# Two gated cross-attention layers: one pass of the second projection over all keys, norm sums from the adds, codes turned as 16-bit words, new orders

## The chip, the cores and the metric

The kernel runs on the 8 cores of one Trainium2 chip. Each core takes 4 of the 32 batches; no core talks to another, and every core loads all weights. The metric is the device time in microseconds of the slowest core. In what follows PE is TensorE, DVE VectorE, ACT ScalarE, POOL GpSimd and SP the engine that only issues DMAs.

## What is computed

```python
x = x + tanh(g_xattn[0]) * att0(layernorm(x), ctx)      # softmax(x ctx^T) ctx
x = x + tanh(g_ffn[0])   * lora_mixture(layernorm(x))   # 8 heads of rank 16, scaled by a router's softmax
x = x + tanh(g_xattn[1]) * att1(layernorm(x), ctx, Wq, bq, Wk, bk)
x = x + tanh(g_ffn[1])   * ffn(layernorm(x))            # gate, up, silu, down, on quantised values

# att1: softmax((x Wq^T + bq)(ctx Wk^T + bk)^T / sqrt(1024)) ctx
# ffn:  xb = bf16(x); q = round(xb*inv / s), s = max|xb*inv| / 127; gate and up = (q @ w.T) * s * s_w
#       inter = bf16(clip(silu(gate) * up)), quantised in the same way, then w_down
```

x and ctx are (32, 128, 1024) in float32; 128 tokens and 128 keys per batch, 512 keys per core.

## The kernel before

A core works on 128x1024 tiles of x, one for each batch, that stay in `xs`. The second attention is rewritten: instead of projecting x, the kernel projects the keys twice, first K^T = Wk ctx^T + bk (`kT`), then G = Wq^T K^T (`gT`), and the scores are layernorm(x) G plus a bias row (`key_bias`). To keep float32 accuracy at one pass per product, each operand is split into a high part (float32r, written by ACT) and a low remainder (DVE's subtraction), and three products are summed: high by high, high by low, low by high (L563, L564, L565).

The projections are 24 chunks. Chunks 0 to 7 give 128 rows of K^T each, for all 512 keys; chunks 8 to 15 give G for the keys of batches 0 and 1 ("pair 0"), chunks 16 to 23 for batches 2 and 3. The second and third group load and split the same 8 weight chunks. A chunk has 8 units (`project.N`, N = 8 chunk + k), each of three matmuls, in one of the two PSUM banks of `kg`. A chunk's weights go through three buffers: SP loads 512 KB (`load_chunk`, L291), ACT copies the high part (`weights`, L438, which waits for the chunk two before it), DVE subtracts (L742). SP's load of chunk i waits for the split of chunk i-3.

All other work is cut into named steps for each batch, and the dictionary `SCHEDULE` writes out the order of the steps on PE, DVE, ACT and POOL by hand; every engine runs its list strictly in order, waiting for semaphores. For batch b:

- `stats1`, `norm1`, `turn1` (eight 128x128 transposes by PE, copied by ACT, L460), `scores0`, `turn_probs0`, `pv0` (six matmuls; the step on DVE adds into x, L826): attention 1.
- `stats2`, `norm2`, `turn2`, `low`, `route`, `turn_low`, `lora` (L859 adds): the mixture.
- `stats3`, `norm3`, `turn3`, `scores1`, `turn_probs1`, `pv1` (L881 adds): attention 2.
- `stats4`, `var4`, `norm4`, `codes` (DVE multiplies by `inv_up`, POOL by `inv_gate`, L384), `scale_u`, `scale_g` (row maxima, L912, then ACT rounds), `turn_u`, `turn_g`, `gate`, `up` (L700), `silu`, `scale_i`, `turn_inter`, `down` (L720, L953): the feed-forward.

Statistics 1 to 3 are two `bn_stats` (L789) and an aggregation (L791) on DVE; statistics 4 use the sum that the add gives and a square on ACT (L489). Reciprocal roots come from POOL (L356). Rounded codes are float32; adding 1.5*2^23 rounds them, the float32 word is turned in two halves, and the ACT copy subtracts the constant. Up's codes are turned in the same two banks as gate's, so gate's turn waits for up's copy. The scores of attention 2 sit in `double[0]` for batches 0 to 2 and in `kg` for batch 3. Batch 3's codes reuse the room of batch 0's.

SP's loads are in a fixed order: halves of chunk 0 between the eight blocks of ctx^T, chunk 1, x of batch 0, chunk 2, ctx, biases, a group of four small rows on one semaphore (two gates, router bias, `inv_inter`) that ACT's `small` waits for, and so on; five broadcast rows of scales follow chunk 17 and wait for the last score product of attention 1. POOL issues the three feed-forward weights.

## Time and profile before

| | us |
|---|---|
| median of 3 runs | 219.8 |
| lowest, highest | 218.78, 220.86 |
| span of the profiled execution, slowest core (core 1) | 222.5 |
| spans of the eight cores | 209.4 to 222.5 |
| median core of die 0, die 1 | 218.2, 215.7 |

The profile is of one execution and of its slowest core; the span runs from that core's first to its last instruction, and is 2.7 us more than the median of the runs. Busy times count overlapping matmuls once; starts of neighbouring matmuls tell what one costs, better than their durations, since they are pipelined. Times in the rows are us from the span's start, those called mean are ns.

### The profile page before, as it was taken

The numbers are of one execution on the slowest core, as the hardware profiler recorded it, in microseconds if no ns is written. First come the engines' busy times: TensorE is split into PE (matmuls) and PEld (weight loads), VectorE is DVE, ScalarE is ACT, GpSimd is POOL, SyncE is SP. The second block draws the span as 40 slices with busy tenths as digits, with TensorE's granted clock in tenths as the row PEclk, the third lists the DMA queues.
The fourth block names the chain that finished last, engine by engine and source line by source line (L and its number), as shares of the span: only waits on it lengthen the run. The fifth ranks groups of instructions, "written<-read, shape, count | busy, mean of one in ns | idle before, by whom it ended". The sixth has DMA issues, their size and how long they took to land.

```text
span 222.5 us, 2969 instructions; the slowest of 8 cores (209.4 to 222.5 us)
## 1 busy us (share of the span) xinstructions
PE 180.5 (81%) x1132; PEld 151.7 (68%) x1132; DVE 151.5 (68%) x277; ACT 95.5 (43%) x169; POOL 55.5 (25%) x48
## 2 busy tenths in 40 slices
PE   0496389999999899999999980079999987888871
PEld 0375278888887689899999970079996975444430
DVE  0675069378889768687584730098967986999875
ACT  2660067531345335435434300244575537678430
POOL 1001024400304100423020020014003520887491
PEclk9999859999999999999999996559999999999998
DMA  5997979360203120234898999973200000020025
GB/s 118 299 320 208 248 241 306 123 269 1 94 3 115 75 81 25 94 99 133 121 230 179 275 129 195 245 179 101 94 3 0 0 3 0 1 94 0 4 95 189
DMA packets 12447, 27.77 MB, mean 125 GB/s; under 512 B 1680, under 2 KB 4752, under 8 KB 12432
## 3 DMA queue, kind: packets, MB, share of 16 engines
q1 hardware_dynamic: 9824, 24.43, 35.5%
q0 software_dynamic: 2608, 3.15, 10.5%
q8 instruction: 9, 0.15, 0.3%
q14 instruction: 6, 0.05, 0.1%
HBM read 28.62 MB, written 2.10 MB: 138 GB/s over the span
## 4 chain that ended last, share of the span: by engine, by line
PE 34%; DVE 24%; DMA 20%; ACT 7%; issue 6%; SPq 5%; POOL 2%; DVEq 0%; POOLq 0%; ACTq 0%
DMA w_raw<-in_w_chunks_dram 13%; DMA ii_bc<-in_inv_inter_dram 7%; DVE w_parts L742 6%; PE kg L563 6%; PE kg L564 6%; PE kg L565 6%; PE single L589 3%; PE double L571 3%; ACT w_parts L438 3%; DVE sm L912 3%; DVE stats L789 2%; SPq L304 2%; DVE xn L797 2%; DVE ffn_tiles L909 2%; DVE ffn_tiles L921 2%
## 5 line engine op out<-in xcount | busy, mean ns | idle before, releaser
L563 PE MATMUL kg<-kT_parts,w_parts 128*128 128x256 f32 x128 | 38.6, 302 | 13.7 <-DVE w_parts L742 13.7
L742 DVE TENSOR_TENSOR w_parts<-w_raw,w_parts 128x1024 fp32r<-128x1024 f32 x23 | 31.2, 1358 | 25.9 <-ACT w_parts L438 25.8
L356 POOL TENSOR_TENSOR rstd<-var_eps,minus_half 128x1 f32<-128x1 f32 x16 | 11.8, 739 | 122.6 <-DVE var_eps L792 97.2
L564 PE MATMUL kg<-kT_parts,w_parts 128*128 128x256 f32 x128 | 36.5, 285 | 0.0
L565 PE MATMUL kg<-kT_parts,w_parts 128*128 128x256 f32 x128 | 36.5, 285 | 0.0
L563 PEld LDWEIGHTS kg<-kT_parts,w_parts 128*128 128x128 f32 x128 | 24.8, 194 | 14.5 <-DVE w_parts L742 14.1
L563 PE MATMUL kg<-ctxT_parts,w_parts 128*128 128x512 f32 x64 | 27.3, 426 | 8.7 <-DVE ctxT_parts L753 8.7
L438 ACT ACTIVATE w_parts<-w_raw 128x1024 fp32r<-128x1024 f32 x23 | 24.3, 1057 | 16.8 <-DMA w_raw<-in_w_chunks_dram 16.8
L564 PE MATMUL kg<-ctxT_parts,w_parts 128*128 128x512 f32 x64 | 25.9, 404 | 0.0
L565 PE MATMUL kg<-ctxT_parts,w_parts 128*128 128x512 f32 x64 | 25.8, 402 | 0.0
L564 PEld LDWEIGHTS kg<-kT_parts,w_parts 128*128 128x128 f32 x128 | 24.8, 194 | 0.3
L565 PEld LDWEIGHTS kg<-kT_parts,w_parts 128*128 128x128 f32 x128 | 24.8, 194 | 0.0
L563 PEld LDWEIGHTS kg<-ctxT_parts,w_parts 128*128 128x128 f32 x64 | 12.5, 196 | 12.0 <-issue 8.7
L362 POOL TENSOR_TENSOR ctx_parts<-ctx_raw,ctx_parts 128x1024 fp32r<-128x1024 f32 x4 | 10.8, 2691 | 26.4 <-ACT ctx_parts L431 26.4
L789 DVE BATCH_NORM_STATS2 stats<-xs 128x6 f32<-128x512 f32 x24 | 15.4, 682 | 1.7 <-DMA xs<-in_x_dram 1.6
L460 ACT ACTIVATE xT<-double 128x512 f32<-128x512 f32 x16 | 8.7, 594 | 15.5 <-PE double L571 15.5
L565 PEld LDWEIGHTS kg<-ctxT_parts,w_parts 128*128 128x128 f32 x64 | 12.6, 197 | 2.8
L453 ACT ACTIVATE gT<-kg 128x256 f32<-128x256 f32 x16 | 6.2, 385 | 18.9 <-PE kg L565 18.9
L564 PEld LDWEIGHTS kg<-ctxT_parts,w_parts 128*128 128x128 f32 x64 | 12.6, 197 | 2.1
L589 PE MATMUL single<-ctxT_raw,xT 128*128 128x128 f32 x64 | 9.6, 314 | 4.5 <-ACT xT L460 4.5
L589 PEld LDWEIGHTS single<-ctxT_raw,xT 128*128 128x128 f32 x64 | 9.2, 226 | 5.1 <-ACT xT L460 4.9
L797 DVE TENSOR_SCALAR xn<-xs,mv,rstd 128x1024 f32<-128x1024 f32 x12 | 11.5, 961 | 1.6 <-POOL rstd L356 1.6
(151 smaller groups left out, 356.4 us busy)
## 6 DMA issues: line engine op xcount, KB each, us to landing
w_raw<-in_w_chunks_dram SPq DMA_DIRECT2D x23, 512.0 KB, 5.6
ctxT_raw<-in_ctx_T_dram SPq DMA_DIRECT2D x8, 256.0 KB, 8.3
xs<-in_x_dram SPq DMA_DIRECT2D x4, 512.0 KB, 9.8
ctx_raw<-in_ctx_dram SPq DMA_DIRECT2D x4, 512.0 KB, 9.5
...
wuT<-in_w_up_T_dram POOLq DMA_DIRECT2D x1, 1024.0 KB, 19.5
...
```

Of the source, the lines that this page charges most:

```text
L356: nc.gpsimd.tensor_tensor(rstd[:, b, n:n + 1], var_eps[:, b, n:n + 1], minus_half[:, :], ALU.pow).then_inc(ln_rstd[n].sem, 1)
L362: nc.gpsimd.tensor_tensor(ctx_parts[b][:, 1, :], ctx_raw[:, b % 2, :], ctx_parts[b][:, 0, :].bitcast(F32), ALU.subtract).then_inc(ctx_lo_d ...
L438: nc.scalar.activation(w_hi[:, i % 2, :, :].rearrange("p k m -> p (k m)"), w_raw[:, i % RAW, :], ACT.Copy).then_inc(w_hi_done.sem, 1)
L460: nc.scalar.activation(xT[:, b % 2, 4 * h:4 * h + 4, :].rearrange("p k t -> p (k t)"), banks(b, h), ACT.Copy).then_inc(copied[name].sem, 1)
L563: nc.tensor.matmul(bank, w_hi[:, i % 2, k, :], of_hi, start=(k == 0), stop=False)
L564: nc.tensor.matmul(bank, w_hi[:, i % 2, k, :], of_lo, start=False, stop=False)
L565: ins = nc.tensor.matmul(bank, w_lo[:, i % 2, k, :], of_hi, start=False, stop=(k == KD - 1))
L571: ins = nc.tensor.transpose(bank[:, k * P:(k + 1) * P], src[:, (4 * h + k) * P:(4 * h + k + 1) * P], ident[:, :])
L589: ins = nc.tensor.matmul(single[b % 2][:, 0:P], xT[:, b % 2, k, :], ctxT_raw[:, k, b * P:(b + 1) * P], start=(k == 0), stop=(k == KD - 1))
L742: nc.vector.tensor_tensor(w_lo[:, i % 2, :, :].rearrange("p k m -> p (k m)"), w_raw[:, i % RAW, :], w_hi[:, i % 2, :, :].rearrange("p k m ...
L789: ins = nc.vector.bn_stats(stats[:, b, n, 6 * h:6 * h + 6], xs[:, b, h * HALF:(h + 1) * HALF])
L797: nc.vector.tensor_scalar(dst, xs[:, b, :], mv[:, b, n, 0:1], rstd[:, b, n:n + 1], ALU.subtract, ALU.mult).then_inc(ready.sem, 1)
```

## The change

- The second projection is 8 chunks (8 to 15) of 512 columns; 16 chunks in all. Their matmuls have the form of the first eight.
- Statistics 2 and 3 are made like 4: the add on DVE gives the sum of x (for x2 the add becomes a scalar_tensor_tensor, to have one), `mean` scales it, `squares` on ACT sums the squared deviations, `variance` finishes. All of them share one buffer of squares.
- The rounding constant gets 2^14 added, so the code's low 16 bits hold it as an integer plus 2^14. PE transposes these words (stride 2) by a 16-bit identity into one bank, up's into bank 1 and gate's into bank 0; one ACT copy of 1024 words reads them as int16.
- Score banks of attention 2 alternate between `double[0]` and `kg`; feed-forward banks alternate between two pairs; batch 3's codes have a room of their own, and batch 1's lie where the weight chunks were.
- Every broadcast row and every feed-forward weight has its own semaphore; `inv_inter` leaves the small group.
- All four orders are new, and SP's order is a list too.

```diff
     "tensor": """
-project.0-2 project.8-11 project.3-5 project.12 project.6 turn1.0 project.7 project.13-14 scores0.0 project.15-22
...
-turn_g.2 gate.2 turn_u.3 up.2 turn_g.3 gate.3 up.3 turn_inter.1 down.1 turn_inter.2 down.2 turn_inter.3 down.3
+project.0 turn1.0 project.1-4 scores0.0 project.5-13 turn1.1 project.14-15 turn_probs0.0 scores0.1 project.16 pv0.0
+project.17-24 turn2.0 project.25-29 low.0 project.30-33 turn_low.0 project.34-39 lora.0 project.40-44 turn_probs0.1
+project.45 turn1.2 project.46-47 pv0.1 project.48-53 scores0.2 project.54-61 turn2.1 turn_probs0.2 project.62-63 low.1
+project.64-71 turn_low.1 pv0.2 project.72 lora.1 project.73-77 turn1.3 project.78-80 scores0.3 project.81-82 turn2.2
+project.83-85 low.2 turn_probs0.3 project.86-90 turn_low.2 project.91-93 lora.2 project.94-100 pv0.3 project.101-114
+turn2.3 project.115-117 low.3 project.118-124 turn_low.3 project.125-126 turn3.0 project.127 turn3.1 scores1.0 lora.3
+turn_probs1.0 scores1.1 pv1.0 turn3.2 turn_probs1.1 scores1.2 pv1.1 turn3.3 turn_probs1.2 scores1.3 pv1.2 turn_u.0
+turn_probs1.3 up.0 turn_g.0 pv1.3 gate.0 turn_g.1 gate.1 turn_u.1 up.1 turn_inter.0 down.0 turn_inter.1 turn_g.2
+down.1 turn_u.2 gate.2 turn_g.3 up.2 gate.3 turn_u.3 up.3 turn_inter.2 down.2 turn_inter.3 down.3
     "vector": """
...
+weights.11 low.2 route.2 turn_low.2 weights.12 norm3.0 lora.2 mean3.2 turn_probs0.3 weights.13 var3.2 pv0.3 mean2.3
+var2.3 norm2.3 weights.14-15 norm3.1 halve.0 low.3 route.3 turn_low.3 norm3.2 scores1.0 lora.3 turn_probs1.0 mean3.3
+scores1.1 var3.3 pv1.0 mean4.0 norm3.3 var4.0 turn_probs1.1 norm4.0 codes.0 scores1.2 pv1.1 mean4.1 scale_u.0 var4.1
+turn_probs1.2 scores1.3 norm4.1 scale_g.0 pv1.2 mean4.2 turn_probs1.3 codes.1 var4.2 scale_g.1 norm4.2 pv1.3 scale_u.1
+gate.0 scale_g.2 silu.0 mean4.3 gate.1 scale_i.0 codes.2 silu.1 var4.3 down.0 scale_i.1 norm4.3 scale_u.2 down.1
+scale_g.3 gate.2 codes.3 scale_u.3 silu.2 gate.3 scale_i.2 silu.3 scale_i.3 down.2-3
...
     "gpsimd": """
...
+var1.0-1 ctx.0 var2.0 ctx.1 var1.2-3 ctx.2 var2.1 ctx.3 var2.2 load_ffn.0 var3.0-1 var2.3 load_ffn.2 load_ffn.1
+var3.2-3 var4.0 codes.0 var4.1 codes.1 var4.2 codes.2 gate.0 silu.0 gate.1 silu.1 var4.3 codes.3 down.0 gate.2 silu.2
+gate.3 silu.3 down.1-2
+""",
+    "sync": """
+x.0 first.0 ctxT.0 first.1 ctxT.1-4 w.1 ctxT.5-7 small.0 x.1 bias.0 w.2 ctx.0 w.3 up.0 ctx.1 x.2 ctx.2 down.0 w.4-5
+x.3 w.6-7 ctx.3 w.8 ii.0 w.9-13 row.0 w.14 row.1 w.15 row.2-4 store.0-7
 """}
...
-ROUND = 1.5 * 2.0 ** 23
+BIAS16 = 2.0 ** 14
+ROUND = 1.5 * 2.0 ** 23 + BIAS16
...
-    CHUNKS = KD + PAIRS * KD
+    CHUNKS = 2 * KD
...
+            def squares(n):
+                def square(b):
+                    act.wait_ge(mean_done[n].sem, mean_done[n].at(b))
+                    if last_squares:
+                        act.wait_ge(last_squares[0].sem, last_squares[0].at(last_squares[1]))
+                    last_squares[:] = [squares_done[n], b]
+                    nc.scalar.activation(deviations[:, :], xs[:, b, :], ACT.Square, bias=neg_mean[:, b, n:n + 1],
+                                         accum_out=sq_sum[:, b, n:n + 1]).then_inc(squares_done[n].sem, 1)
...
-            def codes_T(name, dst):
+            def codes_T(name, dst, h):
                 def copy(b):
...
+                    act.wait_ge(turned[name].sem, turned[name].at(b))
+                    nc.scalar.activation(dst[b].rearrange("p k t -> p (k t)"), ffn_bank[b][h].bitcast(I16), ACT.Identity,
+                                         bias=-BIAS16).then_inc(copied[name].sem, 1)
...
+                bank = kg[:, i % 2, :]
+                of_hi, of_lo = (ctxT_hi[:, k, :], ctxT_lo[:, k, :]) if i < KD else (kT_hi[:, k, :], kT_lo[:, k, :])
...
+                    if b == 0:
+                        pe.wait_ge(ctxT_loaded[k], 16)
                     ins = nc.tensor.matmul(single[b % 2][:, 0:P], xT[:, b % 2, k, :], ctxT_raw[:, k, b * P:(b + 1) * P],
...
-                elif b < NB - 1:
-                    pe.wait_ge(x3_done.sem, x3_done.at(b - 1))
-
-                pe.wait_ge(gT_done.sem, gT_done.at(KD * (b // 2 + 1) - 1))
+                elif b >= 2:
+                    pe.wait_ge(x3_done.sem, x3_done.at(b - 2))
+
+                pe.wait_ge(gT_done.sem, gT_done.at(KD - 1))
...
+            def turn_bits(src, n, bank, ev):
+                out16 = bank.bitcast(BF16)
+                for k in range(n):
+                    ins = nc.tensor.transpose(out16[:, k * P:(k + 1) * P], src[:, k * P:(k + 1) * P], ident16[:, :])
+                ins.then_inc(ev.sem, 1)
...
-                nc.vector.tensor_tensor(xs[:, b, :], double[b % 2][:, :, :].rearrange("p h n -> p (h n)"), xs[:, b, :],
-                                        ALU.add).then_inc(x2_done.sem, 1)
...
+                nc.vector.scalar_tensor_tensor(xs[:, b, :], double[b % 2][:, :, :].rearrange("p h n -> p (h n)"), 1.0, xs[:, b, :],
+                                               ALU.mult, ALU.add, accum_out=x_sum[:, b, 2:3]).then_inc(x2_done.sem, 1)
...
+            def halve(_):
+                v.wait_ge(row_loaded[3], 16)
+                nc.vector.tensor_scalar(swu_bc, swu_bc, 0.5, None, ALU.mult).then_inc(swu_halved, 1)
```

## Rows read from the trace of the kernel before

**Rows 1.** The page: its span, busy times of the engines, granted clock in 40 slices.
```profile
span 222.5 us, 2969 instructions; the slowest of 8 cores (209.4 to 222.5 us)
...
PE 180.5 (81%) x1132; PEld 151.7 (68%) x1132; DVE 151.5 (68%) x277; ACT 95.5 (43%) x169; POOL 55.5 (25%) x48
...
PEclk9999859999999999999999996559999999999998
```

**Rows 2.** PE in order of time, 0 to 60: start, duration, line, tiles, count, wait.
```profile
8.69 0.76 PE L563 MATMUL kg<-ctxT_parts,w_parts 128*128 128x512 f32 x1 [8.69 <-DVE ctxT_parts L753]
...
13.45 0.39 PE L565 MATMUL kg<-ctxT_parts,w_parts 128*128 128x512 f32 x1
...
18.92 0.39 PE L565 MATMUL kg<-ctxT_parts,w_parts 128*128 128x512 f32 x1
...
28.74 3.78 PE L589 MATMUL single<-ctxT_raw,xT 128*128 128x128 f32 x16 [4.50 <-ACT xT L460]
```

**Rows 3.** Who waited for whom: total us, times, longest.
```profile
ACT gates L423 <- DMA ii_bc<-in_inv_inter_dram: 12.1, 1, 12.1
```

**Rows 4.** PE in order of time, second projection.
```profile
114.77 0.28 PE L563 MATMUL kg<-kT_parts,w_parts 128*128 128x256 f32 x1
...
117.17 0.28 PE L565 MATMUL kg<-kT_parts,w_parts 128*128 128x256 f32 x1
...
145.88 0.58 PE L563 MATMUL kg<-kT_parts,w_parts 128*128 128x256 f32 x1 [13.43 <-DVE w_parts L742]
...
175.57 0.28 PE L565 MATMUL kg<-kT_parts,w_parts 128*128 128x256 f32 x1
```

**Rows 5.** The chain that ended last, in order of time: start, us, what.
```profile
45.55 1.78 PE single L589 x16
...
102.32 0.87 PE double L571 x8
...
104.62 1.86 PE single L622 x16
...
115.05 28.44 DMA w_raw<-in_w_chunks_dram
```

**Rows 6.** DVE in order of time: one row of the start, then the tail.
```profile
17.44 1.28 DVE L789 BATCH_NORM_STATS2 stats<-xs 128x6 f32<-128x512 f32 x2 [1.59 <-DMA xs<-in_x_dram]
...
173.24 2.65 DVE L797 TENSOR_SCALAR xn<-xs,mv,rstd 128x1024 f32<-128x1024 f32 x1
...
195.32 1.12 DVE L909 TENSOR_SCALAR ffn_tiles<-xs,sm,rstd 128x1024 bf16<-128x1024 f32 x1
...
196.47 1.23 DVE L921 TENSOR_TENSOR ffn_tiles<-ffn_tiles,ctxT_raw 128x1024 f32<-128x1024 bf16 x1
...
197.73 1.22 DVE L912 TENSOR_REDUCE sm<-ffn_tiles 128x1 f32<-128x1024 f32 x1
...
199.25 0.73 DVE L933 SCALAR_TENSOR_TENSOR ffn_tiles<-single,sm,ctxT_raw 128x512 f32<-128x512 f32 x1
...
219.39 0.69 DVE L959 TENSOR_TENSOR xs<-xs,ffn_tiles 128x512 f32<-128x512 f32 x1
```

**Rows 7.** Groups by line and form: count, busy us, mean ns, idle before.
```profile
L742 DVE TENSOR_TENSOR w_parts<-w_raw,w_parts 128x1024 fp32r<-128x1024 f32 x23 | 31.2, 1358 | 25.9 <-ACT w_parts L438 25.8
...
L438 ACT ACTIVATE w_parts<-w_raw 128x1024 fp32r<-128x1024 f32 x23 | 24.3, 1057 | 16.8 <-DMA w_raw<-in_w_chunks_dram 16.8
...
L356 POOL TENSOR_TENSOR rstd<-var_eps,minus_half 128x1 f32<-128x1 f32 x16 | 11.8, 739 | 122.6 <-DVE var_eps L792 97.2 <-DVE var_eps L895 25.4
...
L789 DVE BATCH_NORM_STATS2 stats<-xs 128x6 f32<-128x512 f32 x24 | 15.4, 682 | 1.7 <-DMA xs<-in_x_dram 1.6
...
L489 ACT ACTIVATE deviations<-xs,sm 128x1024 bf16<-128x1024 f32 x4 | 4.6, 1147 | 3.6 <-DVE sm L890 3.6
...
L881 DVE SCALAR_TENSOR_TENSOR xs<-double,sm,xs 128x1024 f32<-128x1024 f32 x3 | 3.8, 1279 | 0.5 <-PE double L603 0.5
```

**Rows 8.** POOL in order of time, the code product of batch 1.
```profile
172.14 3.20 POOL L384 TENSOR_TENSOR ffn_tiles<-ffn_tiles,ctxT_raw 128x1024 f32<-128x1024 bf16 x1 [0.63 <-DVE ffn_tiles L909]
```

More of the change, by code:

```diff
@@ L31 @@
-project.96-99 low.2 project.100-106 turn2.3 project.107-113 low.3 project.114-122 turn_low.2 turn_low.3 project.123-125
-turn3.0 project.126-127 lora.2 project.128 lora.3 scores1.0 project.129-133 turn_probs1.0 project.134-138 pv1.0
-project.139-146 turn3.1 project.147-156 scores1.1 project.157-159 turn3.2 project.160-168 turn_probs1.1 turn_u.0
-project.169-170 pv1.1 project.171-174 turn_g.0 project.175-177 gate.0 project.178-181 up.0 project.182-191 turn3.3
-scores1.2 scores1.3 turn_probs1.2 turn_u.1 turn_probs1.3 pv1.2 pv1.3 turn_inter.0 down.0 turn_g.1 gate.1 turn_u.2 up.1
@@ L44 @@
-weights.12 stats2.3 weights.13 low.2 norm2.3 weights.14 route.2 norm3.0 stats3.1 weights.15 low.3 route.3 norm3.1
-turn_low.2 turn_low.3 weights.16 lora.2 weights.17 scores1.0 stats3.2 turn_probs1.0 lora.3 weights.18 stats3.3 pv1.0
-stats4.0 weights.19 norm3.2 var4.0 norm4.0 weights.20 codes.0 scale_u.0 scores1.1 weights.21 scale_g.0 turn_probs1.1
-weights.22 pv1.1 stats4.1 weights.23 var4.1 gate.0 norm4.1 codes.1 norm3.3 scale_u.1 silu.0 scale_g.1 scores1.2
-scale_i.0 scores1.3 turn_probs1.2 turn_probs1.3 pv1.2 stats4.2 pv1.3 var4.2 stats4.3 norm4.2 codes.2 var4.3 scale_u.2
@@ L49 @@
-down.0 scale_g.2 norm4.3 codes.3 scale_u.3 gate.1 scale_g.3 gate.2 silu.1 silu.2 scale_i.1 gate.3 scale_i.2 silu.3
-down.1 scale_i.3 down.2 down.3
+stats1.0 ctxT.0 norm1.0 ctxT.1-4 weights.1 ctxT.5-7 stats1.1 small.0 norm1.1 weights.2 scores0.0 project.7
+turn_probs0.0 weights.3 project.15 pv0.0 mean2.0 scores0.1 var2.0 norm2.0 stats1.2 weights.4 project.23 split_up.0
+norm1.2 low.0 route.0 turn_low.0 weights.5 project.31 lora.0 weights.6 stats1.3 project.39 turn_probs0.1 mean3.0
+weights.7 project.47 pv0.1 mean2.1 var2.1 scores0.2 norm2.1 weights.8 project.55 low.1 norm1.3 var3.0 project.63
@@ L61 @@
-weights.23 stats4.1 gate.0 project.183 turn3.2 project.191 turn3.3 scale_u.1 scores1.2 turn_probs1.2 scores1.3
-turn_probs1.3 scale_i.0 turn_u.1 stats4.2 turn_inter.0 scale_g.1 stats4.3 turn_g.1 scale_u.2 turn_u.2 scale_g.2 turn_g.2
-scale_u.3 gate.1 turn_u.3 scale_g.3 gate.2 turn_g.3 scale_i.1 gate.3 turn_inter.1 scale_i.2 turn_inter.2 scale_i.3
-turn_inter.3
+ctxT.0-4 turn1.0 weights.1 ctxT.5-7 small.0 project.7 weights.2 ctx.0 turn1.1 scores0.0 project.15 turn_probs0.0
+weights.3 split_up.0 mean2.0 ctx.1-2 scores0.1 turn2.0 weights.4 project.23 low.0 project.31 weights.5 turn_low.0
@@ new lines, in store @@
+            def store(unit):
+                b, h = divmod(unit, NH)
+                cols = slice(h * HALF, (h + 1) * HALF)
+                if b < NB - 1:
+                    sp.wait_ge(out_done.sem, out_done.at(b, h + 1))
+                else:
+                    sp.wait_ge(last_out, h + 1)
+                sp.dma_start(out[b][:, cols], xs[:, b, cols]).then_inc(out_stored, 16)
+            run("sync", {"first": load_first, "ctxT": load_ctxT, "w": load_chunk, "ctx": load_ctx, "x": load_x, "bias": load_bias, "small": load_small,
+                 "ii": load_ii, "up": load_up, "down": load_down, "row": load_row, "store": store})
```

310 lines of the change are left out of this document (138 added, 172 removed).

## The prediction, made before the changed kernel ran

> **What bounds the kernel now.** I read five views. The page first [rows 1]: TensorE (PE) is busy for 81% of 222.5 us, VectorE (DVE) for 68%, so neither bounds the whole; their idle times must lie in different stages. The order of time on PE at the start comes second [rows 2]: the first matmul starts at 8.69, and PE then stands idle for 4.50 us before the first score product at 28.74, which took 3.78 us: the page's clock row reads 5 tenths there (27.8 to 33.4), the lower level of 1.2 GHz, behind that idle time. The waits name the cause [rows 3]: ScalarE (ACT) sat 12.1 us on the row `inv_inter`, one of four "small" loads on one semaphore, with the copy of turned x queued behind it. PE in the middle comes third [rows 4]: steady, except for 13.43 us before 145.88, when a weight chunk was late; the chain of waits shows it as 28.44 us of one DMA, issued behind five broadcast rows and two expert-weight loads [rows 5]. Last comes the DVE from 173.24 on [rows 6]: nearly gapless until the last add at 219.39+0.69 = 220.08, then 2.4 us of store. So: a loading stage to 32, a PE stage to 175.9 with one hole, then a DVE tail.
>
> **Projection.** Before, key chunks 0 to 7 are 24 matmuls of 512 columns each, and chunks 8 to 23 are 24 of 256. A step of 512 columns is (18.92-13.45)/24 = 0.228 us [rows 2]; of 256, (117.17-114.77)/20 = 0.120 [rows 4]. The second projection goes from 16x24x0.120 = 46.1 to 8x24x0.228 = 43.8 us: 2.3 us off PE, no more, for the columns are the same. The Trainium skill (TensorE: Matmul & The Clock Gate, Back-to-back issue gap) gives columns/2.4 GHz plus 2.5 ns, 109 and 216 ns; by it the two sums would be an estimated 41.9 and 41.5 us, a gain of 0.4. The rows are slower than the page's gap at both sizes.
> What really goes is the preparation of 8 chunks: 8x1.06 us on ACT, 8x1.36 on DVE [rows 7], and 8x0.5 MB of loads. On DVE and ACT it lay under PE, so it is worth nothing there by itself; if that cover went, it would be 11 us of DVE. The loads are worth the 13.4 us hole, since half as many chunks must come in.
>
> **Start.** x0 is now loaded first and `inv_inter` is out of the small group. Before, the 3.5 MB up to x0 had landed at 17.4 [rows 6]; the same bytes now end with the last ctxT block, so at about 17.4. Units 0 to 4 and turn1.0 are done by then. The score product of batch 0 waits for that last block: 17.4 + 1.8 = 19.2, at half clock 21. I take 19.5 for the moment when unit 5 starts. Nothing then waits for `inv_inter`: its use is in the tail. What is late next is ctxT blocks 5 to 7, split on DVE at about 18.7, which fits. The extra 16-bit identity on GpSimd (POOL) lies under the loading.
>
> **PE stage.** From there to the end of unit 127: 123 units x 3 x 0.228 = 84.1; turned x: 7 turns (turn1.1 to 1.3 and four turn2) x 0.87 = 6.1, turn3.0 0.9; three score products x 1.78 = 5.3 (the first, at the lower clock, took 3.78); four `low` x 1.86 = 7.4 [rows 5]; four pv0 and three lora x 6 x 0.228 = 9.6; small turns 0.6. Together 114.0. For PE's small waits I make the same sum over 28.74 to 132.45 before: 49 key units 33.5, 80 of 0.36 28.8, eight turns 7.0, score products 3.8+5.3, `low` 7.4, nine products of six steps 12.3, scores1.0 2.0, small turns 0.7 = 100.8, where 103.7 went by. So 2.9. End of unit 127: 19.5+114.0+2.9 = 136.4, against 175.9 before [rows 4].
> In this stage the squares go to ACT: eight more at 1.15 us and a read-out of the sum that I put at 0.2, 10.8 in all, and sixteen of the 24 `bn_stats` leave DVE, 16x0.68 = 10.9 [rows 7]. The chain to a variance is a square of 1.35 and two column operations where it was two `bn_stats` of 0.68 and two column operations: equal within 0.3. ACT has 16 chunks x 1.06 less in work than it could need for that, and PE covers it; uncovered it would cost at most 10.8. x2 becomes a form with a running sum, like x3's 1.28 [rows 7]; a plain add of this width costs no less than 1.22 (the codes' product at 196.47 [rows 6]), so at most 0.5 us over four, hidden.
> DMAs: SP now issues row 0 between chunks 13 and 14, row 1 before chunk 15, rows 2 to 4 behind it, and POOL starts the three expert loads one by one. Before, 4.5 MB (five rows of 2.0, two loads of 1.0 as written, one chunk) took 28.44 us, 0.158 MB/us. Chunk 15 has 0.5 of row, its own 0.5 and at most 1.0 of an expert load ahead: 12.7 us, against 21 units x 0.684 + 2.7 = 17 us until its split. It fits by 4 us; chunk 14 by more. If it did not, ACT would wait at its copy with gT's and turn2.3's copies queued behind, and PE after them (rival B).
>
> **Tail.** New: pair 1 no longer runs under attention 2 of pair 0, so attention 2 and the last feed-forward lie for all four batches behind unit 127. First the fill. On PE in order: turn3.1 0.87, scores1.0 about 2.0 (1.78 plus the bias product), lora.3 1.37, scores1.1 2.0, pv1.0 1.37 = 7.6; then x3.0 1.3, mean, square and variance 1.65, the power on POOL 0.74 [rows 7], and some 0.1 us at each of seven hand-overs: norm4.0 starts 12 us after unit 127, at 148.4. Score banks now alternate, so scores1.1 need not wait for x3.0; otherwise 2 us more.
> Then DVE sets the pace. Before, 173.24 to 220.08 = 46.8 us, its waits included, hold: norm3.3, norm4 and codes of batches 2 and 3, six scales, gates 1 to 3, four silu, four intermediate scales, four outputs, attention of batches 2 and 3. From norm4.0 after the change the same work is there but for norm3.3 (2.65 when held up, about 0.8 when not), and besides: norm4.0, 4.1 (2x1.15), codes.0, .1 (2x1.26), scale_u.0 and scale_g.0 (2x1.52), gate.0 0.7, x3.1 1.36, mean and variance 0.3 [rows 6]: 10.2. So 46.8+10.2-1.7 = 55.3 us to the last add: 148.4+55.3 = 203.7, and 2.4 of store: 206.1.
> Turning codes as 16-bit words takes no DVE work away. PE turns cost 0.109 each now [rows 5]; 16-bit ones I bound by 0 and by that, and take the old price, nearest in shape. One ACT copy of 1024 words replaces two of 512: bounds 1.05 (the weight copy [rows 7]) and 1.19; even. Up's copy no longer holds gate's turn back, worth 2 us on a chain, which I leave in the range. POOL's work is unchanged.
>
> **Sum.** 222.5 becomes 206.1 in the profiled execution. That execution lies 2.7 us above the 219.8 median of the runs shown. I take off 1.1 of it, not all, since part of it may be its long hole, which goes: 205.0.
>
> **Rivals.**
> A, the forecast: hole gone, PE to 136, DVE tail of 67 us. Range 201 to 209. Chance 0.47.
> B, the hole stays: rows and expert loads still crowd out chunk 14 or 15, or the halved up-scale row, on which DVE waits with low.3 and scores1.0 queued behind it. For it: 4 us of slack only, and 28.44 us in the row. Against: one row ahead instead of five. Price 5 to 8: 210 to 213. Chance 0.17.
> C, the port: a DVE operation that starts beside a POOL product waits for it. norm3.3 took 2.65 us while POOL's code product ran its 3.20 from 172.14 [rows 6, 8]; yet norm4.3 beside another took 1.12. Four code products, each holding one operation up by 1.9, are 7.6, of which about 2 are in the 46.8 already: +5, so 210. Chance 0.12. The Trainium skill (SBUF — State Buffer, SBUF: two separate sides) says that DVE and GpSimd share a port pair as an exclusive lock, the loser blocked for the whole instruction; by that rule this would be the usual case, and the first row agrees, the second doesn't.
> D, a tighter tail: with four batches open at once DVE does not wait at all, and the first products flow; 5 to 8 us less, 197 to 200. For it: one transpose step instead of two, own banks. Chance 0.17.
> E, slower: the tail's batches run one behind the other. From norm4.3 at 195.32 to the last add is 24.8 us for one batch; four in series are 99, the end 148+99+2.4 = 250. It decides from the point where the tail behind 136.4 is over 86.1 us, that is, where DVE idles some 16 us more than before. Against it: the orders interleave two batches, and before, DVE had about nine tenths of the time filled. Chance 0.07, for this and whatever else ends at or above the old time.
> That the second projection saves nothing by itself is part of A: 2.3 us.
>
> **Numbers.** A to D hold 0.93. Range 197 to 213, from D's low end to B's high end, with about 0.15 outside. The measurement can tell about 1%: faster than 217.6 needs the forecast to miss by less than 12.6 us: 0.90; within 1% 0.05; slower 0.05.
>
> **What would show it.** Right: first score product before 21 us; no PE wait over 2 us between 20 and 135; last projection matmul at 134 to 140; norm4.0 about 12 us behind it; DVE over 85% busy from there to the last add. Wrong: ACT's chunk copy waiting for a DMA; unit 127 later than 142; a tail over 75 us with DVE idle (chains) or with norms over 1.5 us (port).

## The result, and the profile after

The changed kernel takes 207.75 us (median of 4 runs, 206.29 to 208.82), the kernel before 220.33 beside it (218.78 to 221.51): a ratio of 0.943, 95% interval 0.936 to 0.950. The forecast was 205.0, with a range of 197 to 213. In some executions the cores of one die are held back at a lower clock: ratios leave such executions out, b3_one_pass had two without, and in one series (after_again, a2, a3 and a4_fill below), where cores 4 to 7 were held back in every kernel, only cores 0 to 3 of the profiles are compared and no ratio is given.

The page of the changed kernel, slowest core:

```profile
span 206.4 us, 2552 instructions; the slowest of 8 cores (202.3 to 206.4 us)
...
PE 172.5 (84%) x940; PEld 134.8 (65%) x940; DVE 123.7 (60%) x261; ACT 95.3 (46%) x161; POOL 50.9 (25%) x49
...
PEclk9999999999999999999999999999999999789978
```

Against [rows 1] the clock row has lost its two dips at the start and in the middle and has got two new ones in the last fifth; they matter below.

PE of the changed kernel in order of time (start, duration, line, tiles, count, wait in brackets), the points that the forecast named:

```profile
13.55 0.77 PE L576 MATMUL kg<-ctxT_parts,w_parts 128*128 128x512 f32 x1 [13.55 <-DVE ctxT_parts L777]
14.11 0.63 PE L577 MATMUL kg<-ctxT_parts,w_parts 128*128 128x512 f32 x1
14.54 0.63 PE L578 MATMUL kg<-ctxT_parts,w_parts 128*128 128x512 f32 x1
14.96 1.91 PE L584 MATMUL double<-ident,xn 128*128 128x128 f32 x8
...
20.01 1.95 PE L604 MATMUL single<-ctxT_raw,xT 128*128 128x128 f32 x16
21.71 0.48 PE L576 MATMUL kg<-ctxT_parts,w_parts 128*128 128x512 f32 x1
...
135.91 0.40 PE L578 MATMUL kg<-kT_parts,w_parts 128*128 128x512 f32 x1
```

The first score product runs at the full clock, 1.95 us where [rows 2] had 3.78. From 21.71 to 137 PE has no wait above 0.9 us: the hole of [rows 4] is gone. Unit 127 ends at 136.3. The first matmul, though, comes at 13.55, later than the 8.69 before. ScalarE (ACT) waited for the first ctx^T block (first line, the wait in brackets); the second line is the group of those loads (KB each, median us from issue to landing):

```profile
12.04 0.63 ACT L430 ACTIVATE ctxT_parts<-ctxT_raw 128x512 fp32r<-128x512 f32 x1 [3.88 <-DMA ctxT_raw<-in_ctx_T_dram]
```

```profile
ctxT_raw<-in_ctx_T_dram SPq DMA_DIRECT2D x8, 256.0 KB, 11.1
```

DVE of the changed kernel in the tail, in the same columns; norm4.0, norm4.3, and the two last outputs:

```profile
148.09 0.82 DVE L835 TENSOR_SCALAR kT_room<-xs,neg_mean,rstd 128x1024 bf16<-128x1024 f32 x1 [0.15 <-POOL rstd L367]
...
177.23 0.81 DVE L835 TENSOR_SCALAR ctx_room<-xs,neg_mean,rstd 128x1024 bf16<-128x1024 f32 x1
...
200.89 0.75 DVE L968 SCALAR_TENSOR_TENSOR ctx_room<-single,sm,ctxT_raw 128x512 f32<-128x512 f32 x1 [2.27 <-PE single L744]
...
203.29 0.69 DVE L974 TENSOR_TENSOR xs<-xs,ctx_room 128x512 f32<-128x512 f32 x1
```

The tail is what lies behind norm4.0, the norm ahead of the first feed-forward. norm4.0 starts 11.8 us after unit 127, and the last add ends at 203.98, 55.9 us after norm4.0. Busy time of each engine in the tails, first the kernel before (from norm3.3 on), then after (from norm4.0 on):

```profile
173.24:220.08 46.84, 37.47 (x224) 24.06 (x223) 41.24 (x85) 25.90 (x45) 26.12 (x18) 1.00 0.11 39
```

```profile
148.09:203.98 55.89, 38.66 (x224) 20.37 (x223) 46.92 (x96) 30.09 (x42) 29.12 (x21) 0.94 0.09 33
```

After the bounds and the length stand PE, its weight loads, DVE, ACT and POOL, then the granted clock (1.00, and 0.94 after), the DMA share and GB/s. DVE idled 5.6 us in the tail before, and 9.0 in the longer one after.

### The profile page after: what moved, and what is told of

Its sections match the earlier page's. It is cut to its first block, busy times and chain, and to the rows that moved or that the text cites. A ratio compares the mean times of both kernels' runs of the same rounds, so it can differ in the third digit from the quotient of the medians.

```text
span 206.4 us, 2552 instructions; the slowest of 8 cores (202.3 to 206.4 us)
## 1 busy us (share of the span) xinstructions
PE 172.5 (84%) x940; PEld 134.8 (65%) x940; DVE 123.7 (60%) x261; ACT 95.3 (46%) x161; POOL 50.9 (25%) x49
## 4 chain that ended last, share of the span: by engine, by line
PE 74%; DVE 9%; DMA 5%; issue 4%; ACT 4%; POOL 3%; SPq 0%; DVEq 0%; POOLq 0%
PE kg L576 14%; PE kg L578 14%; PE kg L577 14%; DMA ctxT_raw<-in_ctx_T_dram 5%; PE double L584 4%; PE single L637 4%; PE single L604 3%; PE single L744 3%; DVE sm L924 2%; PE double L678 2%; PE kg L678 2%; PE single L718 2%; PE single L584 1%; PE double L616 1%; PE double L618 1%
## 5 line engine op out<-in xcount | busy, mean ns | idle before, releaser
L367 POOL TENSOR_TENSOR rstd<-var_eps,minus_half 128x1 f32<-128x1 f32 x16 | 8.8, 552 | 109.1 <-DVE var_eps L828 71.3
L766 DVE TENSOR_TENSOR w_parts<-w_raw,w_parts 128x1024 fp32r<-128x1024 f32 x15 | 18.3, 1223 | 14.2 <-ACT w_parts L449 14.2
L576 PE MATMUL kg<-kT_parts,w_parts 128*128 128x512 f32 x64 | 25.8, 403 | 0.0
L578 PE MATMUL kg<-kT_parts,w_parts 128*128 128x512 f32 x64 | 25.0, 391 | 0.0
L577 PE MATMUL kg<-kT_parts,w_parts 128*128 128x512 f32 x64 | 25.0, 390 | 0.0
L576 PEld LDWEIGHTS kg<-ctxT_parts,w_parts 128*128 128x128 f32 x64 | 12.4, 194 | 15.8 <-issue 13.5
L449 ACT ACTIVATE w_parts<-w_raw 128x1024 fp32r<-128x1024 f32 x15 | 15.8, 1055 | 9.7 <-PE kg L578 9.7
L503 ACT ACTIVATE deviations<-xs,neg_mean 128x1024 bf16<-128x1024 f32 x12 | 13.8, 1149 | 12.3 <-DVE neg_mean L822 12.2
L578 PEld LDWEIGHTS kg<-kT_parts,w_parts 128*128 128x128 f32 x64 | 12.0, 188 | 2.6
L576 PEld LDWEIGHTS kg<-kT_parts,w_parts 128*128 128x128 f32 x64 | 12.0, 188 | 2.3
L577 PEld LDWEIGHTS kg<-kT_parts,w_parts 128*128 128x128 f32 x64 | 12.0, 188 | 2.2
L835 DVE TENSOR_SCALAR xn<-xs,neg_mean,rstd 128x1024 f32<-128x1024 f32 x12 | 9.8, 812 | 4.4 <-POOL rstd L367 2.2
L460 ACT ACTIVATE kT_parts<-kg,bk_col 128x512 fp32r<-128x512 f32 x8 | 5.5, 689 | 9.7 <-PE kg L578 9.6
L584 PE MATMUL double<-ident,xn 128*128 128x128 f32 x64 | 9.2, 291 | 0.0
L584 PEld LDWEIGHTS double<-ident,xn 128*128 128x128 f32 x64 | 8.3, 152 | 1.2 <-issue 0.2
## 6 DMA issues: line engine op xcount, KB each, us to landing
ctxT_raw<-in_ctx_T_dram SPq DMA_DIRECT2D x8, 256.0 KB, 11.1
```

Source lines behind the costliest of these rows:

```text
L367: nc.gpsimd.tensor_tensor(rstd[:, b, n:n + 1], var_eps[:, b, n:n + 1], minus_half[:, :], ALU.pow).then_inc(ln_rstd[n].sem, 1)
L449: nc.scalar.activation(w_hi[:, i % 2, :, :].rearrange("p k m -> p (k m)"), w_raw[:, i % RAW, :], ACT.Copy).then_inc(w_hi_done.sem, 1)
L503: nc.scalar.activation(deviations[:, :], xs[:, b, :], ACT.Square, bias=neg_mean[:, b, n:n + 1], accum_out=sq_sum[:, b, n:n + 1]).then_inc( ...
L576: nc.tensor.matmul(bank, w_hi[:, i % 2, k, :], of_hi, start=(k == 0), stop=False)
L577: nc.tensor.matmul(bank, w_hi[:, i % 2, k, :], of_lo, start=False, stop=False)
L578: ins = nc.tensor.matmul(bank, w_lo[:, i % 2, k, :], of_hi, start=False, stop=(k == KD - 1))
```

## The experiments

### What makes the hole

**b1_small_alone**: the kernel before, `inv_inter` out of the small group.

```diff
-            for dst, src in ((gates[:, 0:2], g_xattn), (gates[:, 2:4], g_ffn), (br_bc[:, :], router_b), (ii_bc[:, :], inv_inter)):
+            for dst, src in ((gates[:, 0:2], g_xattn), (gates[:, 2:4], g_ffn), (br_bc[:, :], router_b)):
...
+            sp.dma_start(ii_bc[:, :], inv_inter.partition_broadcast(P)).then_inc(ii_loaded, 16)
             LATE = 2 * KD + 2
...
-                act.wait_ge(small_loaded, 16 * 4)
+                act.wait_ge(small_loaded, 16 * 3)
```

> The kernel before, with inv_inter taken out of the group of small rows and loaded later on a semaphore of its own. If the idle PE ahead of 28.74 us is ScalarE standing at the small group's semaphore, that wait (12.1 us) shrinks to under 3 us, the first score product starts at 23 to 24 us at the full clock, and the kernel ends 5 to 6 us earlier, at about 214.5. Rival: the late weight chunk's hole around 130 to 145 us is set by the loads alone and swallows what the start gives; then the hole grows from 13.4 to 18 or more and the time falls by less than 1.5 us.

Measured: 218.0 us, ratio 0.989 (0.981 to 0.998). On all cores the first score product starts at 22.9 to 23.6 and takes 1.95 to 2.05 us, where core 1 before had 28.74 and 3.78. The hole, PE's wait for a late weight chunk, is 4.2 to 12.2 us, where it was 6.1 to 13.4 before; on core 1, 11.09:

```profile
137.94 0.58 PE L567 MATMUL kg<-kT_parts,w_parts 128*128 128x256 f32 x1 [11.09 <-DVE w_parts L746]
```

So the reading of [rows 3] holds: the row in the group costs 5.5 us at the start of core 1. Core 1 was the slowest core, though: the median of the cores goes from 26.0 to 23.1, 2.9 us, and by the ratio some 2.4 us reach the end, not the 5 to 6 expected. The hole did not swallow the gain either, as the rival had it.

**b2_rows_spread**: the kernel before, the five rows spread among chunks 18 to 20.

```diff
-            for dst, src in ((ig_bc, inv_gate), (iu_bc, inv_up), (swg_bc, s_wgate), (swu_bc, s_wup), (swd_bc, s_wdown)):
-                sp.dma_start(dst, src.partition_broadcast(P)).then_inc(scales_loaded, 16)
+            rows = ((ig_bc, inv_gate), (iu_bc, inv_up), (swg_bc, s_wgate), (swu_bc, s_wup), (swd_bc, s_wdown))
             for i in range(LATE, CHUNKS):
                 load_chunk(i)
+                for dst, src in rows[i - LATE:i - LATE + 1] if i < LATE + 2 else rows[2:] if i == LATE + 2 else ():
+                    sp.dma_start(dst, src.partition_broadcast(P)).then_inc(scales_loaded, 16)
```

> The kernel before, with the five broadcast rows of scales no longer issued together ahead of chunk 18's load but one behind chunk 18, one behind 19, three behind 20. If the hole of 13.4 us comes from the chunk queued behind five rows, the hole falls under 4 us and the time to 208 to 212. Rival: the two expert loads on GpSimd's queue are what delays it; then the hole stays over 9 us and the time over 216.

Measured: 222.4 us, ratio 1.014 (1.008 to 1.020), holes of 6.3 to 15.7, over 9 on six of the eight cores: the expectation missed, and the numbers are those of its rival. But the hole has another owner. DVE of this kernel, core 1, in order of time, and under it the transfer in the chain that ended last:

```profile
145.26 0.43 DVE L888 TENSOR_SCALAR ctxT_raw<-ctxT_raw 128x512 f32<-128x512 f32 x1 [13.34 <-DMA ctxT_raw<-in_s_wdown_dram]
```

```profile
124.34 20.90 DMA ctxT_raw<-in_s_wdown_dram
```

The chunk is in time now, and DVE stands 13.34 us at the halving of the scale row, which waits for all five rows on one semaphore; the splits of the chunks queue behind it. The same stretch by windows (columns as above):

```profile
115.00:125.00 10.00, 10.00 (x76) 9.34 (x75) 5.57 (x10) 4.17 (x10) 0.00 (x0) 1.00 1.00 203
125.00:135.00 10.00, 9.45 (x75) 8.99 (x73) 6.61 (x14) 3.05 (x5) 1.99 (x3) 1.00 1.03 246
135.00:145.00 10.00, 0.00 (x0) 0.00 (x0) 0.00 (x0) 0.00 (x0) 0.00 (x0) 0.63 0.99 230
```

For 30 us the DMA engines are busy all the time. Order alone then only chooses who is late. Who fills them is seen in the kernel before, core 1, 105 to 145, by queue (packets, MB, share of the time of the 16 engines): q0 holds POOL's three expert loads, q1 all that SP issues.

```profile
q0 software_dynamic: 2252, 2.80, 53.2%
q1 hardware_dynamic: 1542, 5.09, 45.3%
```

A megabyte of the expert loads takes the engines 7.6 us there, one of SP's loads 3.6.

**b4_expert_late** takes the first two expert loads out of that stretch: they are issued with the third.

```diff
-stats1.0 ctx.0 stats1.1 ctx.1 stats2.0 stats2.1 stats1.2 stats1.3 ctx.2 stats3.0 ctx.3 stats2.2 stats2.3 project.68
+stats1.0 ctx.0 stats1.1 ctx.1 stats2.0 stats2.1 stats1.2 stats1.3 ctx.2 stats3.0 ctx.3 stats2.2 stats2.3
...
-                if (i, k) == (KD, 4):
+                if (i, k) == (KD + 2, 4):
                     pool.wait_ge(chunk_done.sem, chunk_done.at(KD - 1))
                     nc.gpsimd.dma_start(wuT[:, :, :], w_up_T.rearrange("(k p) i -> p k i", p=P)).then_inc(ffn_loaded, 16)
```

> The kernel before, with its first two expert loads (w_up_T, w_down_T, 1.0 MB each) issued where the third one is, at 126.6 in place of 102.5 on core 1; the rows stay together ahead of chunk 18. Theory (volume): from 108 to 145 the DMA engines of core 1 are busy nearly all the time, and whatever comes last in that stretch makes the hole, the chunk in the kernel before, the last row when the rows are spread. With 2.0 of some 4.5 MB taken out from in front, chunk 18 lands at about 115 + 2.5/0.158 = 131 in place of 143.5; the hole of 6.1 to 13.4 us falls to 0 to 3 on every core, and the time to 213 (ratio 0.95 to 0.98), the rest going into the later expert weights or the tail. Rival (the rows and chunk themselves are slow, whoever is beside them): the hole stays above 6 on cores 1 and 5, the time within 1% of before. Third way: the hole moves to gate.0, the first to need the expert weights, which then land at 126 + 3 x 10 to 160: no change of the time but no wait before 146.

Measured: 214.8 us, ratio 0.972 (0.964 to 0.979). No core has a wait in the projection above 0.9 us between 72 and 150. Core 1 ends it at 166.9, against 175.8. What is late next is gate.0, which needs the third load:

```profile
156.12 3.60 PE L700 MATMUL double<-ctx_raw,ffn_tiles 128*128 128x512 bf16 x8 [6.26 <-DMA ctx_raw<-in_w_gate_T_dram]
```

So the hole came of full DMA engines in 105 to 145, and without two expert loads they have room. On core 1, 13.43 us of it go and 6.26 us come back here; its last add is 9.9 us earlier (210.2 for 220.1), of which 1.8 were there at the first score product (26.98 for 28.74). The volume theory fits, with the third way beside it. But what b4 moves is the dearest traffic of the stretch, on another queue; that two megabytes of SP's loads would have done the same was not tried.

**a1_rows_together** asks the same of the kernel after: all five rows ahead of chunks 14 and 15.

```diff
-x.3 w.6-7 ctx.3 w.8 ii.0 w.9-13 row.0 w.14 row.1 w.15 row.2-4 store.0-7
+x.3 w.6-7 ctx.3 w.8 ii.0 w.9-13 row.0-4 w.14-15 store.0-7
```

> The changed kernel with all five rows issued ahead of chunk 14's load, as before they stood ahead of chunk 18. If the place of the rows in the queue keeps the hole away, chunk 14 lands some 20 us after its issue instead of 10, PE idles 3 to 6 us around 118 us, and the time is 210 to 213. Rival: with half the second projection's loads gone there is room anyway; the PE idles under 1 us and the time stays at 207 to 208.

Measured: 206.9 us, ratio 0.937 (0.930 to 0.944), no wait on PE above 0.9 between 17 and 147. In the new kernel the place of the rows costs nothing. DMA share in this stretch after the change is 0.92, 0.49 and 0.96 in the 10 us windows from 105 to 135, where before it was 0.91 to 1.06 up to 145. Two things make that room, and no run takes them apart: eight chunks fewer, and two of the three expert loads now issued behind the last chunk (at 117.7 and 118.9, the chunk at 107.1), as b4 would have it.

### What the one pass brings, and what the orders

**b3_one_pass**: the kernel before with 16 chunks in its old orders.

```diff
-    CHUNKS = KD + PAIRS * KD
+    CHUNKS = 2 * KD
...
-                    bank, of_hi, of_lo = kg[:, i % 2, 0:PTOK], kT_hi[:, pair, k, :], kT_lo[:, pair, k, :]
+                    bank, of_hi, of_lo = kg[:, i % 2, :], kT_hi[:, :, k, :], kT_lo[:, :, k, :]
```

> The kernel before with one part of the change alone: the second projection made once, 16 chunks, the old orders with the dropped units left out, old statistics, old turns, old banks. Mine: the projection ends at about 143 us with no hole, but attention 2 and the feed-forward then follow in an order in which batches 0 and 1 run nearly alone, DVE idles over 12 us after 143, and the time is 216 to 221: the one pass gives little until the orders are new. Rival: the one pass carries the gain by itself, 206 to 210.

Measured: 222.2 and 222.75 us in two runs, beside 217.8 to 220.9 for the kernel before; no ratio with an interval. That is a little above the 216 to 221 expected, and by itself the one pass gains nothing. Behind the projection DVE idles 16.1 of 77.6 us, as expected. Core 0 of the profile ends its projection at 140.3, without a hole, starts norm4.0 at 154.8 and ends its last add at 217.9. Taken apart against the kernel after, core 3: the first score product starts 8.2 us later (28.21 against 20.01), from there to norm4.0 it is 1.5 us less (126.6 against 128.1), and from norm4.0 on it takes 7.2 more (63.1 against 55.9); sum 13.9, the two ends being 217.9 and 204.0. One pass moves the projection's end some 36 us forward (140.3 for 175.9), and in the old orders all of it comes back as work that had run under PE and now lies behind it. (That its hole is gone says little of the rows: here they stand behind the last chunk.) The gain needs the rest of the change; of the 7.2 us of the tail, a7 below lays 5.3 to the 16-bit words, which leaves some 2 for the orders and banks.

**a2_half_width**: the kernel after, the second projection in 256-column steps, twice as many, in the same 8 chunks.

```diff
+                if i >= KD:
+                    half, cols = kg[:, i % 2, k // 4 * 256:k // 4 * 256 + 256], slice(k // 4 * 256, k // 4 * 256 + 256)
+                    for kk in (2 * (k % 4), 2 * (k % 4) + 1):
...
+                        nc.tensor.matmul(half, w_hi[:, i % 2, kk, :], kT_hi[:, kk, cols], start=(kk == 0), stop=False)
```

> The changed kernel with the second projection's matmuls 256 columns wide, twice as many, on the same 8 weight chunks: the width of before without its second loads. By the steps of 0.120 and 0.228 us the eight chunks take 46.1 instead of 43.8 us on PE: unit 127 ends 2.3 us later and so does the kernel. By the page's gap formula (TensorE: Matmul & The Clock Gate) it would be an estimated 0.4 us. If PE did not set the pace there, nothing moves.

Measured, cores 0 to 3: from the first score product to norm4.0 131.9, 132.4, 133.0 and 132.1 us, where after_again, the kernel after once more beside it, had 130.5, 130.5, 129.3 and 129.2. The medians differ by 2.4; the forecast's term was 2.3. The kernels of a3 and a4_fill, in the same series with full-width steps, had 129.2 to 130.7, so all four cores of a2 lie above all twelve without its edit.

> The changed kernel itself, beside the next three on the same chip: 206 to 209, ratio to the kernel before 0.943 as measured, last projection matmul at 136, norm4 of batch 0 at 148, last add at 204 in the profile.

after_again itself (no edit) shows the spread: norm4.0 at 145.3 to 147.7, last adds at 198.9 to 204.3.

### The start

**a3_x0_third**: x of batch 0 behind the first ctx^T block, to bring the first matmul forward.

```diff
-x.0 first.0 ctxT.0 first.1 ctxT.1-4 w.1 ctxT.5-7 small.0 x.1 bias.0 w.2 ctx.0 w.3 up.0 ctx.1 x.2 ctx.2 down.0 w.4-5
+first.0 ctxT.0 x.0 first.1 ctxT.1-4 w.1 ctxT.5-7 small.0 x.1 bias.0 w.2 ctx.0 w.3 up.0 ctx.1 x.2 ctx.2 down.0 w.4-5
```

> The changed kernel with x of batch 0 loaded third, behind half of weight chunk 0 and the first ctx^T block, and the DVE's first two steps exchanged. In the changed kernel the first matmul starts at 13.6 us, 3.5 later than I forecast, on a ctx^T block that landed 10.4 us after its issue. If what is queued ahead decides, that block lands by 9 us and the first matmul starts at about 10; unit 5 then starts at 20 to 20.5 instead of 21.7, since the score product still waits for the last ctx^T block, and the kernel gains 1 to 1.5 us. Rival: the blocks in flight share the engines whatever their order; the first matmul stays after 12.5 and nothing is gained.

Measured, cores 0 to 3: first matmul at 7.5 to 8.8 in place of 9.5 to 10.6, then 2.0 to 2.8 us of idle PE before turn1.0, since x is late in turn; the score product starts at 17.5 to 18.1 (16.0 to 17.2 before), norm4.0 at 147.7 to 148.4, against 145.3 to 147.7. No gain: in this kernel the first matmul is not what sets the stage's end; PE then waits for the norm of x.

### The squares and the 16-bit words

**a5_moments_dve**: the kernel after with statistics 2 and 3 by `bn_stats` on DVE.

```diff
+                for h in range(NH):
+                    ins = nc.vector.bn_stats(stats[:, b, 6 * h:6 * h + 6], xs[:, b, h * HALF:(h + 1) * HALF])
+                link(ins)
+                link(nc.vector.bn_aggr(mv[:, b, :], stats[:, b, :]))
```

> The kernel after, with the statistics of the second and third norms taken by DVE again (two bn_stats and a bn_aggr in place of the two one-column steps; ScalarE's eight squares of that kind gone). Theory (the swap is hidden): DVE has 8 x about 1.4 us more to do between 21 and 137, where TensorE sets the pace without a wait; no change, 206 to 209, norm4.0 within 0.5 us of its place after a first score product, ratio 0.938 to 0.948. Rival: DVE becomes late for the chunk splits or routing in that stretch, and PE waits; 3 to 8 us more (ratio 0.955 to 0.98).

Measured: 209.4 us, ratio 0.948 (0.941 to 0.955). The interval overlaps that of the kernel after, but the cores agree: first score product to norm4.0 is 130.4 in the median (130.3 to 132.3), where seven of eight cores of the kernel after have 128.1 to 128.5. Of the 2.2 us, 1.9 are there at turn2.0 (21.5 us after the first score product in the median, for 19.6), where PE waits 1.3 to 1.7 us for norm2.0 on every core, and 0.35 come between unit 127 and norm4.0. Core 6:

```profile
40.31 1.09 PE L584 MATMUL double<-ident,xn 128*128 128x128 f32 x8 [1.27 <-DVE xn L844]
```

DVE and POOL of the same core, in order of time:

```profile
37.40 2.85 DVE L844 TENSOR_SCALAR xn<-xs,neg_mean,rstd 128x1024 f32<-128x1024 f32 x1 [0.47 <-POOL rstd L367]
```

```profile
37.33 2.38 POOL L373 TENSOR_TENSOR ctx_parts<-ctx_raw,ctx_parts 128x1024 fp32r<-128x1024 f32 x1
```

And the same two steps in the kernel after, core 3:

```profile
38.37 0.81 DVE L835 TENSOR_SCALAR xn<-xs,neg_mean,rstd 128x1024 f32<-128x1024 f32 x1 [0.67 <-POOL rstd L367]
```

```profile
38.55 2.89 POOL L373 TENSOR_TENSOR ctx_parts<-ctx_raw,ctx_parts 128x1024 fp32r<-128x1024 f32 x1 [0.21 <-ACT ctx_parts L442]
```

In a5 POOL starts its subtraction 0.07 us before the norm, and the norm takes 2.85 in place of 0.81. After the change the norm starts first, is done in 0.81, and it is POOL's instruction that is longer, 2.89 for 2.38. So the swap of statistics is worth something, though not for the work it takes off DVE: in this order it keeps a norm out of POOL's way. A run with bn_stats and POOL's step moved away, which would show how much of the 1.9 us is the collision, was not made.

**a7_words32**: the kernel after with codes turned as 32-bit words, in two halves through one bank, so that gate's and up's codes stay apart. The second half waits for the copy of the first; in the kernel before, halves of one tile had two banks, so this isn't the old turn in every point, but what 32-bit words cost in the new orders and banks.

```diff
-                turn_bits(codes_bits_u[b], KD, ffn_bank[b][1], turned["qu"])
+                for h in range(NH):
+                    if h:
+                        pe.wait_ge(copied["qu"].sem, copied["qu"].at(b, h))
+                    turn_half(codes_u[b], h, ffn_bank[b][1], turned["qu"])
```

> The kernel after, with the codes turned as 32-bit words again, in two halves through one bank with a copy between them, as before (the orders stay those of after). Theory: 16-bit words save per turn of 1024 codes 8 x (0.109 - 0.06) = 0.4 us on PE and one wait for ScalarE's copy, some 1 us of latency; of twelve turns only those on the path of the tail count; 0 to 2 us slower, ratio 0.943 to 0.952. Rival (the turns are on the path in the whole tail): the wait for a copy stands eight times in the tail, 4 to 5 us slower, ratio 0.96 to 0.97.

Measured: 212.6 us, ratio 0.963 (0.957 to 0.969). norm4.0 is where it was (144.3 to 146.9), and from there to the last add it is 61.4 us in the median of the cores (59.4 to 62.0), against 56.0: +5.3. PE waits eight times for the copy of a first half; the first row is such a wait, the second the wait for the copy behind it (core 2):

```profile
164.11 0.66 PE L585 MATMUL single<-ident,w_room 128*128 128x128 f32 x4 [0.69 <-ACT w_room L519]
165.45 1.90 PE L725 MATMUL single<-ctx_raw,w_room 128*128 128x512 bf16 x8 [0.69 <-ACT w_room L519]
```

The rival holds. A 16-bit turn of 1024 codes takes PE 0.45 us (eight in a row, 0.055 apart) and ACT one copy of 1.02; the 32-bit one takes 8 x 0.109 = 0.9, and its second half stands behind ACT.

### The tail

**a4_fill** and **a4_fill_again** are one kernel: the kernel after, with eight products into two banks that nobody reads any more ahead of turn_inter.1 and of turn_inter.3. PE was idle there for 2.59 and 1.67 us, and the products of down.1 and down.3 behind took 3.25 and 3.50 us. PE of the kernel after:

```profile
177.90 0.40 PE L693 MATMUL single<-ident,w_room 128*128 128x128 bf16 x4 [2.59 <-ACT w_room L528]
...
178.98 3.25 PE L744 MATMUL single<-wdT,w_room 128*128 128x512 bf16 x8
...
194.31 1.90 PE L744 MATMUL double<-wdT,kT_room 128*128 128x512 bf16 x8 [0.69 <-ACT kT_room L532]
197.88 0.40 PE L693 MATMUL single<-ident,ctx_room 128*128 128x128 bf16 x4 [1.67 <-ACT ctx_room L528]
198.97 3.50 PE L744 MATMUL single<-wdT,ctx_room 128*128 128x512 bf16 x8 [0.69 <-ACT ctx_room L532]
```

```diff
-down.1 turn_u.2 gate.2 turn_g.3 up.2 gate.3 turn_u.3 up.3 turn_inter.2 down.2 turn_inter.3 down.3
+down.1 turn_u.2 gate.2 turn_g.3 up.2 gate.3 turn_u.3 up.3 turn_inter.2 down.2 fill.1 turn_inter.3 down.3
...
+            def fill(b):
+                pe.wait_ge(x3_done.sem, x3_done.at(NB - 1))
+                for k in range(8):
+                    nc.tensor.matmul(kg[:, k % 2, :], quT[1][:, 0, :], wuT[:, k, :], start=True, stop=True)
```

(fill.0 stands behind down.0 in the same way.)

> The changed kernel with eight 512-column matmuls on unused data into a free bank put on PE in two gaps of the tail, behind down.0 and behind down.2; they leave the outputs as they are. In the changed kernel PE idles 2.6 and 1.7 us there and down.1 and down.3 then take 3.25 and 3.50 us instead of 1.90, the granted clock reading 0.86 and 0.80 in those stretches. If the idle time brings the lower clock, both products take 1.9 and the kernel ends 1.5 to 3 us earlier. Rival: the clock had fallen on the whole thin stretch before (160 to 172), and eight matmuls change nothing or cost up to 1.8 us at the end.

> The same edit as a4_fill (8 idle-time products ahead of down.1's turns and 8 ahead of down.3's, on banks that nothing reads any more), measured again, since the other die was disturbed then. Theory: the two matmul groups of down.1 and down.3 run at the full clock, 1.9 in place of 3.3 to 3.5 each, so norm4.0 to the last add falls from 55.9 to about 54 and the time to 205.5 to 206.5 (ratio to before about 0.933). Rival: the fill delays the turns that wait in PE's own queue, and it is a wash: ratio 0.94 to 0.945, 55.5 to 56.5 from norm4.0 on.

Measured, first time, cores 0 to 3: 53.4 to 55.3 us from norm4.0 to the last add, beside 53.7 to 58.0 in after_again; the two ranges overlap. Second time: 204.6 us (203.3 to 205.2, 6 runs), ratio 0.928 (0.923 to 0.933), and 53.4 on every core, where the kernel after had 55.4 to 56.1. PE of core 1:

```profile
177.30 1.90 PE L750 MATMUL single<-wdT,w_room 128*128 128x512 bf16 x8 [0.24 <-ACT w_room L532]
...
195.92 1.90 PE L750 MATMUL single<-wdT,ctx_room 128*128 128x512 bf16 x8 [0.69 <-ACT ctx_room L532]
```

The down products run at 1.90 us, and the clock row of its page is 9 in all forty slices. This version beats both kernels. It makes products that nothing reads; what they change is the clock behind them.

## Why the prediction was right or wrong

**Projection, held.** 2.3 us for the step size: 2.4 measured (a2), steps still 0.23 and 0.12 apart. By the formula of the Trainium skill (TensorE: Matmul & The Clock Gate, Back-to-back issue gap), which is given there for an isolated matmul, a2 should have cost an estimated 0.4; the measurement decides against it.

**Start, missed.** Unit 5 was to start at 19.5; it started at 21.71 on the slowest core. The failed step is "Units 0 to 4 and turn1.0 are done by then": it took the landing of the last load from [rows 6] and put no time on the first, nor on PE's first steps. The first ctx^T block landed at 12.02, the first matmul came at 13.55, and units 1 to 4 ran from 16.52 to 20.01, ahead of the score product. Nor did they run at full speed: until 17.94 a step of 512 columns took 0.43 us, twice the 0.23 behind it, and turn1.0 kept the next unit off for 1.56 where turn1.1 took 0.79. At the later prices that is 2.2 us less, as much as the miss. The kernel before shows the same 0.43 from its first matmul on (8.69 to 12.89). The profile's column of granted clock reads 1.00 in both stretches, so the starts of the steps are what shows it. The late landing is this core's: its ctx^T blocks took 11.1 us, the other seven cores had 7.3 to 9.4 with the same x ahead, their first matmul at 9.0 to 10.6 and their first score product at 15.8 to 17.6. What holds one core's loads back stays open; the slowest sets the time.

**PE stage, right by two misses.** From the start of unit 5 to the end of unit 127 I had 114.0 of work and 2.9 of small waits; it took 114.6. The work was right to 0.6, the waits carried over from the old orders were not there (PE is busy all of 21.71 to 136.3). Their absence cancels the late start, so unit 127 ends at 136.3 where 136.4 was forecast.

**The hole, right result, and a wrong reason in rival B.** The forecast laid the 28.44 us of [rows 5] to what is queued ahead of the chunk and counted, against rival B, "one row ahead instead of five". b2 and a1 show that the place of the rows is worth nothing or less; b4 shows that the hole goes with two expert loads fewer in the stretch. The rate was off as well: "4.5 MB took 28.44 us, 0.158 MB/us" counts what is queued ahead, but 207 GB/s went by in those 28.44 us, 5.9 MB, with the third expert load among it. That the loads of eight chunks fewer are "worth the 13.4 us hole", as the projection part said, fits but is not shown alone, since two expert loads moved too.

**"Equal within 0.3", hidden squares: mis-sized.** The swap is worth 2.2 us before norm4.0 (a5), and was put at nothing. 0.35 of it lie behind unit 127, near the 0.3 allowed there; what was left out is who collides with whom afterwards.

**Fill, held**: 11.8 for 12.

**Tail, right by two misses.** 55.9 for 55.3. The sum carried 5.6 us of idle DVE over from before ([rows 6] to the last add) and 49.7 of work; measured were 9.0 idle and 46.9 work. Work: norm3.3 now runs at 145.79, ahead of norm4.0, so all of its 2.65 us leave the tail and not the 1.7 that I took off, and the norms that I had at 1.15 and 1.12 took 0.81; that is 1.9 of the 2.8, the rest I did not take apart. Idle: 2.5 us come from the half clock in down.1 and down.3 (a4), which "DVE sets the pace" has no place for. With that filled, DVE is still idle for 6.6 of 53.4 us. Of the signs named in the prediction the one for DVE, over 85% busy from norm4.0 on, was missed by little: 46.92 of 55.89 us are 84%.

**16-bit words, mis-sized.** "Worth 2 us on a chain, which I leave in the range": 5.3 us in these orders (a7). They didn't show as a gain over the forecast; I take it, untested, that the idle time carried over already assumed short chains.

**Rivals.** C, the port, was set against itself by a misreading. norm3.3's 2.65 us and norm4.3's 1.12 [rows 6, 8] follow one rule: POOL's instruction ended at 175.34 and the norm at 175.89; POOL's addition beside norm4.3 ended at 195.89 and that norm at 196.44. In a5 it is 39.71 and 40.25. Each time the norm ends 0.55 us behind POOL, and its length says only how early it had started. After the change none of the sixteen norms of a core was held: all took 0.79 to 0.82 us. The Trainium skill (SBUF — State Buffer, SBUF: two separate sides) calls the shared port pair an exclusive lock: whoever starts first has it for the whole instruction, and of DVE's operations it names those in a two-port mode and those with two SBUF inputs. The norm rows of a5 and of the kernel after agree that the one that starts first wins, in both directions; which mode the norm runs in, no row shows. D, a tail tighter by 5 to 8 us, didn't come by itself; a4 finds 2.5 of it. E was far off: the last add came 67.7 us behind unit 127, and E begins at 86.1.

**From span to time, wrong sign.** I took 1.1 us off the span. The execution whose slowest span was 206.4 took 208.2 us of device time, that of a4 with 202.3 took 204.1: the time is 1.8 above the span. By that the profiled execution of the kernel before, with its span of 222.5, took an estimated 224.3 us, longer than every run shown with it. The forecast span was 206.1, 0.3 from the measured 206.4; this last step is the larger part of what the forecast missed (205.0 against 207.75). That the span came out within 0.3 is luck in good part: in the stage of PE and in the tail, misses of 2 to 3 us cancelled.
